# Edge tiles that belong to one block of nodes, with the node sums in three PSUM banks

## The diff under test

A tile now holds edges of one window only: each window's edges start a new tile, 832 tiles (416 pairs) a pass. Sums stay in PSUM while a window lasts: matmuls add into one of three banks that take turns by window, each matmul is followed by a bf16 matmul of zeros that clears the next bank, and ScalarE copies the previous bank to SBUF at every tile. Bank and row addresses come from tables in SBUF that each engine's sequencer reads four pairs at a time. One-hots and their turned copies are made once, in the convolution pass, stored to DRAM as bytes, and loaded and cast by ScalarE in the attention passes. VectorE weighs all eight heads, with a column of ones in each head's values (33 wide) for the sum of weights; the rescaling acts on the PSUM bank. The index stage finds tiles by a search for window ends, gathers edge lists by an indirect DMA and aligns them by seven predicated shifts.

```diff
+TILES = 16
+DUOS = TILES // 2
+NT = 832
+BLOCKS = NT // TILES
+PAIRS = NT // 2
+RING = 16
+TURNS = PAIRS // RING
+ROUNDS = BLOCKS // 2
...
-NO_GROUP = 440
-BLOCK = 8
-TILES = 2 * BLOCK
-PAIRS = 448
-BLOCKS = PAIRS // BLOCK
...
+def load_words(nc, row, engine, start, tops):
     _, words = nc.values_load_multi_w_load_instructions(
-        row[0:1, bass.ds(start, count)], [engine],
-        skip_runtime_bounds_check_because="windows are clamped to 0..WINDOWS-1 where they are computed")
-    return words
+        row[0:1, bass.ds(start, len(tops))], [engine], skip_runtime_bounds_check_because=IN_RANGE)
+    return [nc.s_assert_within(w, 0, top, skip_runtime_bounds_check_because=IN_RANGE) for w, top in zip(words, tops)]
...
+                    width = P + shift - 1
+                    then(v.copy_predicated(listed[:, :, 0:width], shift_bits[:, k, :, None].to_broadcast([P, CHUNKS, width]),
+                                           listed[:, :, shift:shift + width]))
+                then(v.tensor_copy(unpacked[:], listed[:, :, 0:P]))
+                then(v.tensor_single_scalar(low_bits[:], unpacked[:], P - 1, ALU.bitwise_and))
...
+def gather_tiles(nc, pool, idx, stage, staged, used, fetch):
+    def turn(i, half):
+        r = 2 * i + half
+        first = isinstance(r, int) and r == 0
+        nc.gpsimd.tensor_copy(stage[:, half, :], idx[:, bass.ds(2 * RING * r, 2 * RING)]).then_inc(staged, 1)
+        need_apart(pool, staged, r + 1)
+        for k in range(RING):
+            if not first:
+                need_apart(pool, used, RING * (r - 1) + k + 1)
+            for j in range(2):
+                fetch(k, j, stage[:, half, 2 * k + j:2 * k + j + 1])
+    turn(0, 0)
+    turn(0, 1)
+    with pool.Fori(1, TURNS // 2) as i:
+        turn(i, 0)
+        turn(i, 1)
...
+                def evacuate(n, words, k, j):
+                    w = 2 * (k % LOT_DUOS) + j
+                    source, dest = flat[:, bass.ds(words[w], D)], g.sums[:, bass.ds(words[LOT + w], D)]
+                    act.lower_ap(source)
+                    act.lower_ap(dest)
+                    need(act, summed, n + j)
+                    need_apart(act, evacuated, 2 * n + j)
+                    act.copy(dest, source).then_inc(evacuated, 1)
...
                         act.wait_ge(dist_ready, n + 1)
                         act.activation(hot[:, k], dist[:, k % 2], ACT.Relu, bias=1.0, scale=-1.0).then_inc(hot_ready, 1)
-                one_hots(0)
-                with act.Fori(1, ROUNDS) as i:
-                    one_hots(i)
+                        b, u = divmod(k, DUOS)
+                        if u == 0:
+                            need(act, hot8_stored[b], 16 * i)
+                        act.activation(hot8[:, b, u, :], dist[:, k % 2].rearrange("p j n -> p (j n)"), ACT.Relu,
+                                       bias=1.0, scale=-1.0).then_inc(hot8_made, 1)
...
+                def clear(bank):
+                    return t.matmul(bank, g.zeros_b[:, 0:P], g.zeros_b[:, 0:D], start=True, stop=True, skip_group_check=True)
...
+                        for ap in at + after:
+                            t.lower_ap(ap)
                         t.wait_ge(hot_ready, n + 1)
-                        t.wait_ge(landed[k], 32 * i + 32)
-                        need(t, added, n - 1)
+                        need(t, hot_t8_made, n - 1)
                         for j in range(2):
-                            mm = t.matmul(g.ps[:, k % 2, 0:D], hot[:, k, j, :], rows[:, 2 * k + j, :],
-                                          start=j == 0, stop=j == 1)
-                        mm.then_inc(summed, 1)
-                        if k == AT_TURN:
-                            t.wait_ge(keyed, i + 1)
-                            for q in range(DUO):
-                                tr = t.transpose(g.ps[:, KEY_BANK, q * P:(q + 1) * P],
-                                                 by_head[:, q * TILES:(q + 1) * TILES, :].rearrange("p t h -> p (t h)"), g.ident[:])
-                            tr.then_inc(turned, 1)
+                            tr = t.transpose(g.ps[:, TURN_BANK + k % 2, j * P:(j + 1) * P], hot[:, k, j, :], g.ident[:])
+                        tr.then_inc(hot_turned, 1)
+                        t.wait_ge(g.landed[k], 32 * i + 32)
+                        for j in range(2):
+                            mm = t.matmul(at[j], hot[:, k, j, :], rows[:, (2 * k + j) * D:(2 * k + j + 1) * D],
+                                          start=False, stop=True, skip_group_check=True)
+                            if j == 1:
+                                mm.then_inc(summed, 1)
+                            need(t, evacuated, 2 * n + j)
+                            clear(after[j])
                         if k == AT_CROSS:
...
-LAG_COPY = 1
-LAG_SCORE = 2
-LAG_WEIGH = 13
-LAG_SUM = 14
-LAG_ADD = 15
-SPLIT = 6
-SOFT_TURN, SOFT_CROSS, SOFT_OUT, SOFT_WEIGHTS, SOFT_RESCALE = 2, 3, 4, 5, 7
+LAG_Q = 1
+LAG_SCORE = 3
+LAG_WEIGH = 14
+LAG_SUM = 15
+LAG_EVAC = 16
...
+                def evacuate(t, words, w, first_of_block=None):
+                    source, dest = flat[:, bass.ds(words[w], UROW)], g.sums[:, bass.ds(words[LOT + w], UROW)]
+                    act.lower_ap(source)
+                    act.lower_ap(dest)
+                    if first_of_block is not None:
+                        need(act, rescaled, first_of_block)
+                    need(act, summed, t)
+                    need_apart(act, evacuated, t)
+                    act.copy(dest, source).then_inc(evacuated, 1)
...
-                        d.then_inc(dist_ready, 1)
-                    if now := at(LAG_COPY):
+                            act.wait_ge(hot_t_in[b], 16 * turn + 16)
+                        need(act, q_ready, n - 1)
+                        act.copy(hot_t[:, slot % 2].rearrange("p j e -> p (j e)"), hot_t8[:, b, u, :]).then_inc(t_cast, 1)
...
-                                                   scale=kv[:, 2 * slot + j, ROW + h:ROW + h + 1])
-                        d.then_inc(weighed_too, 1)
+                        par, w = divmod(slot, DUOS)
+                        if w == 0:
+                            act.wait_ge(hot_in[par], 16 * turn + 16)
+                        need(act, summed, 2 * (n - 1))
+                        act.copy(hot[:, slot % 2].rearrange("p j e -> p (j e)"), hot8[:, par, w, :]).then_inc(h_cast, 1)
...
+                def clear(bank):
+                    return t.matmul(bank, g.zeros_b[:, 0:P], g.zeros_b[:], start=True, stop=True, skip_group_check=True)
+                def emit(k, at, i, words):
+                    if k % LOT_DUOS == 0:
+                        words[:] = block_words(32, PE_ENGINE, i, k, PE_TOPS)
+                    w = 2 * (k % LOT_DUOS)
+                    if now := at(LAG_SUM):
                         n, slot, turn = now
-                        q_rows = g.sums[:, bass.ds(windows[k] * UROW + UROW, D)]
-                        t.wait_ge(copied, n + 1)
-                        need(t, multiplied, n - 1)
+                        own = [flat[:, bass.ds(words[LOT + w + j], UROW)] for j in range(2)]
+                        following = [flat[:, bass.ds(words[2 * LOT + w + j], UROW)] for j in range(2)]
+                        for ap in own + following:
+                            t.lower_ap(ap)
+                        t.wait_ge(weighed, n + 1)
+                        t.wait_ge(h_cast, n + 1)
+                        if slot % DUOS == 0:
+                            need(t, rescaled, 2 * turn + slot // DUOS)
                         for j in range(2):
-                            mm = t.matmul(ps[:, Q_BANK + slot % 2, j * D:(j + 1) * D], hot_t[:, slot % 2, j, :], q_rows,
+                            t.matmul(own[j], hot[:, slot % 2, j, :], wv[:, slot % WRING, j, :],
+                                     start=False, stop=True, skip_group_check=True).then_inc(summed, 1)
+                            need(t, evacuated, 2 * n + j)
+                            clear(following[j])
+                    if now := at(LAG_Q):
+                        n, slot, turn = now
+                        q_rows = [g.sums[:, bass.ds(words[w + j], D)] for j in range(2)]
+                        for ap in q_rows:
+                            t.lower_ap(ap)
+                        t.wait_ge(t_cast, n + 1)
+                        need(t, multiplied, n - QRING + 1)
+                        for j in range(2):
+                            mm = t.matmul(ps[:, slot % QRING, j * D:(j + 1) * D], hot_t[:, slot % 2, j, :], q_rows[j],
                                           start=True, stop=True)
                         mm.then_inc(q_ready, 1)
-                    if now := at(0):
-                        n, slot, turn = now
-                        t.wait_ge(hot_ready, n + 1)
-                        need(t, copied, n - 1)
...
-                        if slot % BLOCK == 0:
-                            v.wait_ge(weights_ready, 2 * turn + slot // BLOCK + 1)
```

(202 more changed lines are left out.)

957 lines of the change are left out of this document (474 added, 483 removed).

## The program it belongs to

```python
# graph convolution
h = x @ W
norm = deg_inv_sqrt[src] * deg_inv_sqrt[dst]
out = segment_sum(h[src] * norm[:, None], dst, num_segments=N)
x = layernorm(x + out)
# three attention layers
Q = typed(xh, W_Q[l], node_type); K = typed(xh, W_K[l], node_type); V = typed(xh, W_V[l], node_type)
scores = sum(Q[dst] * typed(K[src], W_E[l], edge_type), -1) / scale * mu[l].T[edge_type]
m = segment_max(scores, dst)
e = exp(scores - m[dst])
s = segment_sum(e, dst)
agg = segment_sum(V[src] * (e / (s[dst] + 1e-10))[..., None], dst)
x = layer_norm(x + agg.reshape(N, D) @ Wo[l] + bo[l])
x = layer_norm(x + gelu(x @ w1[l] + b1[l]) @ w2[l] + b2[l])
```

## Baseline

| | |
|---|---|
| time, median of 3 | 7304.04 us (7299.01 to 7304.88) |
| profiled execution, its own time | 7308.33 us |
| its span | 7306.6 us |
| PE busy | 5982.4 us, 82% of the span |
| PEld (weight load) busy | 4584.5 us, 63% |
| DVE busy | 5248.2 us, 72% |
| ACT busy | 4101.6 us, 56% |
| POOL busy | 4509.1 us, 62% |

### One profiled run, no edit

One profiled execution on the slowest core, in us unless ns is written; L12 is line 12 of the kernel. 1 busy time (PEld: TensorE's weight loads), 2 busy tenths in 40 slices (PEclk: granted clock), 3 DMA queues, 4 the chain that ended last, 5 costly groups with the idle time before them and its releaser, 6 DMA issues. The chain is left out here.

```text
span 7306.6 us, 143325 instructions
## 1 busy us (share of the span) xinstructions
PE 5982.4 (82%) x27722; PEld 4584.5 (63%) x27723; DVE 5248.2 (72%) x13864; ACT 4101.6 (56%) x14030; POOL 4509.1 (62%) x4206
## 2 busy tenths in 40 slices
PE   2477777668999999898899999989889999998980
PEld 1244444457666666787866666668786666666870
DVE  7422222364999999675499999967548999997768
ACT  4233333214888888222488888832247888883222
POOL 9577777625777777233577777723257777773325
PEclk9866666678999999999899999999999999999995
DMA  2344444458777777111877777721196777772113
GB/s 78 89 119 115 118 115 119 110 155 266 213 215 215 216 215 213 37 32 54 285 205 215 216 216 215 215 51 32 31 294 200 215 216 215 216 216 69 32 32 101
DMA packets 609938, 1129.14 MB, mean 155 GB/s; under 512 B 147822, under 2 KB 408245, under 8 KB 609717
## 3 DMA queue, kind: packets, MB, share of 16 engines
q0 software_dynamic: 258048, 822.31, 39.4%
q1 hardware_dynamic: 303433, 265.79, 11.8%
q10 hardware_dynamic: 48364, 39.97, 1.8%
HBM read 949.13 MB, written 185.03 MB: 155 GB/s over the span
## 5 line engine op out<-in xcount | busy, mean ns | idle before, releaser
L1240 POOL DMA_INDIRECT at_kv<-kv_table,at_idx x2688 | 2641.7, 983 | 906.8 <-issue 696.3
L1314 PE MATMUL ps<-sums,at_hot_t 128*128 x5376 | 1529.0, 408 | 98.0 <-issue 39.5
L1351 PE MATMUL ps<-at_kv,at_hot 128*128 128x264 f32 x5376 | 1456.4, 394 | 17.3 <-DVE sums L1451 13.0
L1314 PEld LDWEIGHTS ps<-sums,at_hot_t 128*128 128x128 f32 x5376 | 942.8, 193 | 615.7 <-issue 530.8
L1290 ACT ACTIVATE at_kv<-at_kv 128x32 f32<-128x32 f32 x5376 | 1267.9, 309 | 5.4
L620 PE MATMUL ps<-gc_rows,gc_hot 128*128 128x256 f32 x1792 | 795.0, 591 | 353.3 <-issue 207.8
L582 POOL DMA_INDIRECT gc_rows<-x_scaled,gc_idx x896 | 853.9, 953 | 337.4 <-issue 263.8
L1376 DVE TENSOR_TENSOR at_kv<-ps,at_kv 128x512 f32<-128x512 f32 x1344 | 925.3, 688 | 180.0 <-DMA at_kv<-kv_table,at_idx 114.1
L1351 PEld LDWEIGHTS ps<-at_kv,at_hot 128*128 128x128 f32 x5376 | 926.1, 192 | 134.9 <-issue 24.1
L1258 ACT ACTIVATE at_dist<-iota,at_rec 128x128 f32<-128x128 f32 x2688 | 914.9, 388 | 31.5 <-DMA at_rec<-block_records 31.5
L1424 DVE TENSOR_REDUCE at_score<-at_kv 128x16 f32<-128x512 f32 x1344 | 913.6, 680 | 0.9
(11 more groups left out here) (242 smaller groups left out, 7688.6 us busy)
## 6 DMA issues: line engine op xcount, KB each, us to landing
kv_table<-pj_k SPq DMA_DIRECT2D x150, 384.0 KB, 2.7
kv_table<-pj_v SPq DMA_DIRECT2D x150, 384.0 KB, 3.5
at_kv<-kv_table,at_idx POOLq DMA_INDIRECT x2688, 3.7
at_rec<-block_records SPq DMA_DIRECT2D x168, 234.0 KB
pj_x<-x_state ACTq DMA_DIRECT2D x150, 128.0 KB, 2.4
an_x<-x_state SPq DMA_DIRECT2D x75, 256.0 KB, 2.8
x_state<-an_out SPq DMA_DIRECT2D x75, 256.0 KB, 2.2
gc_rows<-x_scaled,gc_idx POOLq DMA_INDIRECT x896, 2.8
```

The costliest lines, as they stand in the source:

```text
L1240: nc.gpsimd.indirect_dma_start(kv[:, 2 * k + j, 0:ROW], None, g.tab_d.rearrange("t n c -> (t n) c"), bass.IndirectOffsetOnAxis(idx[:, b, 2 ...
L1314: mm = t.matmul(ps[:, Q_BANK + slot % 2, j * D:(j + 1) * D], hot_t[:, slot % 2, j, :], q_rows, start=True, stop=True)
L1351: mm = t.matmul(ps[:, SUM_BANK + slot % 2, 0:UROW], hot[:, slot, j, :], kv[:, 2 * slot + j, D:SLOT], start=j == 0, stop=j == 1)
```

## On the chip

The edit cost 7.5% of the run time.

The kernel after takes 7847.68 us (median of 8, 7819.85 to 7876.68) against 7303.88 us before: 7.47% slower (ratio 1.0747, 95% interval 1.0729 to 1.0766). Fewer tiles, a lighter VectorE and a lighter ScalarE in the attention passes, and a longer time.

A forecast was written before the change was run, and what follows sets the result against it. TensorE was to bound the attention passes at 2.75 us a pair. Savings of 120 us there, 35 in the convolution and 40 in the index stage, less 15, made 180: 7,120 us, 8 in 10 between 6,920 and 7,390.

The forecast's parts named there:

- 120 of it from the attention passes: Attention passes: 40 us taken off each pass, though the engine sum gave 1144 us a pass, 26 us less.
- the gathers' work falls with the tiles: GpSimd's gathers: with 832 tiles they fall to 1033 us an attention pass and 1038 us in the convolution.
- VectorE gets lighter: VectorE, attention passes: loses an addition of 0.482 us a pair, gains at most 0.26 us, no longer the limit.
- clears cost TensorE what the transposes had: TensorE, attention passes: two clears replace the transposes at the same cost, 0.39 us a pair.
- The load, 1.1 us every four pairs: TensorE's sequencer, attention passes: a table load takes 1.1 us every four pairs, half counted as hidden, 0.14 us a pair.
- TensorE keeps its old idle of 0.23 us a pair: TensorE, attention passes: an idle 0.23 us stays within the 2.38 us a pair carried over from before.
- The wait for the rescaled bank: Each block's first sum in the attention passes: its wait for the rescaled bank decides between 0 and 100 us.
- The slower side: Whole kernel: unhidden loads and arithmetic or clears waiting for copies give 2.9 us a pair, 7,350 us; chance 0.27.
- the index stage: Index stage: 200 us of GpSimd distances give way to a shorter histogram, 40 us less.
- the convolution pass: Convolution: fewer gathers, but copies, byte one-hots and table loads bring ScalarE near their pace; 35 us of the possible 79.
- longer table rows: Table rows: being longer and unaligned, they give back about 15 us.

## Looking back

### Why the forecast of a faster kernel was wrong

The forecast was 7,120 us, 180 less, with 120 of it from the attention passes. The main cause of the 7.47%, the largest of three, is that in these passes TensorE and ScalarE stop to read bank and row addresses from SBUF. A run in which every table held the first window's words, so that all sums and queries use one window's banks and rows and the others' are left out, took 7895.98 us with the loads every four pairs, and 7453.74 us with the same words read once a pass: 442 us for the loads, 326 of it on TensorE (with VectorE's small ones) and 116 on ScalarE. Against the kernel after as it is, the first window's words held in registers gave 394 of the 544 us back. Holding the words also takes most of the address arithmetic out of the loop, but that runs while the engines work: in the kernel after, TensorE's stops with a load in them come to 84 us in the first pass, those with arithmetic alone to 3 us.

Point by point:

- **That the gathers' work falls with the tiles** (to 1,033 us an attention pass) was a floor that the pass no longer ran at: 1434 us for the first, with GpSimd idle 779 us in three passes until a buffer was free. The floor itself was somewhat low, as a gather took 1.06 us of work where it had taken 0.98. Even with loads, copies' order and rescaling out of the way it took 1.03 us, and the pass 1173 us.
- **That VectorE gets lighter** was right (1083 to 919 us a pass). The weighing of eight heads took 0.70 us for a pair against 0.55 for six.
- **That clears cost TensorE what the transposes had** was too low: 0.59 us a pair (736.8 / 1248) against 0.39. The granted clock, 0.93 of full speed from the first gather to the last sum where it had been 0.98, adds to TensorE's busy time too: 195 us of the pass were at the lower of its two levels (1.2 GHz), 60 us before. A matmul of the sums took 423 ns on the mean, 394 before, with a median of 386 in both.
- **The load, 1.1 us every four pairs, half of it hidden, 0.14 us a pair**, is the step that failed first, and the term that was most mis-sized. It took the old 16 words for a size that has 24 (1.62 us), and it left out that ScalarE now loads 16 words as often (1.02 us) in the same pass. The loads cost 442 / 1248 = 0.35 us a pair, 1.42 us of the 2.64 us that both take every four pairs. So the half that was counted as hidden is about what came out. What was wrong is the size of one load and the absence of the other. ScalarE's counts because TensorE's clears wait for ScalarE's copies, and the two pauses come one after the other: 2301.6 to 2302.6 on ScalarE and 2303.8 to 2305.5 on TensorE in the block that was looked at, where TensorE's matmuls stood still for 0.58 us behind the first and 1.15 us behind the second. TensorE's next weight load came after an idle time of 1.47 us, when its load of words had ended. This agrees with the Trainium skill, "Perfetto Trace Analysis", Per-engine timelines: by its lifecycle of a sequencer-only instruction, the sequencer fetches the next one only when that one has been executed.
- **That TensorE keeps its old idle of 0.23 us a pair** failed with it. It was busy for 2.66 us and idle for 0.80 us a pair in the first pass (1105.9 of 1437 us over 416 pairs), against 2.38 and, with the load, 0.37 in the forecast. The loads are in both numbers: with the words held in registers TensorE's busy time in the first pass fell from 1106 to 1038 us for the same instructions, at a granted clock of 0.97 for 0.93. What isn't the loads' is the new coupling: the clear that waits for a copy which stands behind a cast (191 us back when both copies were put ahead of the cast, 76 where the loads were already gone), and the first sum of a block, which waits until VectorE has rescaled the bank of running sums, 104 us a pass in the trace.
- **The wait for the rescaled bank** was named in the forecast, as what decides between 0 and 100 us a pass, and it is that size. But the forecast put it at less than nothing: its sum gave 26 us less a pass without this wait, and it took 40. Alone the wait wasn't worth much: leaving the rescaling out gave 43 us, no more than the spread, and the same waiting went to the copies, the casts and the weighed values. With the loads and the copies' order out of the way, leaving it out gave 278 us. In this ring of engines the waits don't add up, since each hides part of the next.
- **The slower side** was foreseen in kind (loads that aren't hidden, clears that wait for copies at each tile) and put at 2.9 us a pair and 7,350 us, with a chance of 0.27. The runs showed 3.45 us. Its size was wrong by the same omissions.
- **The rest was right in sign**: the index stage gave 62 us (forecast 40) and the convolution pass 52 (forecast 35). That pass has the same kind of loads, 1.12 us on TensorE and 1.02 on ScalarE every four pairs, and didn't suffer, because there GpSimd's gathers set the pace (794 us of work and 270 of idle for 832 tiles, 1064 of the pass's 1086 us). The 15 us put on longer table rows are a term that no run shows; what lies outside the index stage and the four passes over the edges grew by 3 us.

The three causes together account for more than the loss: with the words held in registers, the copies ahead of the cast and no rescaling, the kernel took 7099.29 us, 748 less than the kernel after. That this is near the forecast is luck. The gathers set the pace there, at 1.35 us a tile, and not TensorE as forecast, and that kernel leaves out the rescaling and all windows' words but the first's. The clears were in every run, so what they cost by themselves isn't shown. What else stays open is why a gather takes 1.06 us on the mean where it took 0.98, and how the 354 us between the kernel with its tables read once and the one with all three edits divide between copies and rescaling in another order of taking them away, since the two aren't additive.

### What to carry to other kernels

Count a table load as time of the engine that makes it, by the words it reads, and on every engine that the change gives one. Ask what else sets the pace: where two engines release each other at each step, more than half of their loads' time was paid here (1.42 of 2.64 us), and where a third engine's gathers set the pace, none that shows. When several waits share a ring, take them away together before saying what one is worth. And when an edit holds a value still, look in the trace for what else left the loop with it.

### What the runs showed of the hardware

A load of words from SBUF to an engine's registers grows with their number: 0.31 us for one word (VectorE), 1.02 us for 16 on ScalarE and 1.10 to 1.12 us for 16 on TensorE, 1.62 us for 24 on TensorE, which is 0.06 us a word between the last two. The address arithmetic that follows is small (67 ns at the median on TensorE for an instruction of the sums), and away from the loads nearly all of it was done while TensorE worked: stops with arithmetic and no load come to 3 us of a pass of 1434.
